# Delta stage: the carried terms of the second chunk from products between the chunks, in place of a state

### What does this kernel compute?

```python
def step(Sm, inp):                      # over the tokens of a sequence
    q_t, k_t, v_t, b_t, a_t = inp
    Sm = Sm * a_t[..., None, None]
    kv = jnp.einsum('bhk,bhkv->bhv', k_t, Sm)
    u = (v_t - kv) * b_t[..., None]
    Sm = Sm + k_t[..., None] * u[:, :, None, :]
    o = jnp.einsum('bhk,bhkv->bhv', q_t, Sm)
    return (Sm, o)
...
query, key = (l2_norm(query), l2_norm(key))
ctx, _ = gated_delta_rule(query, key, value, beta, alpha)
ctx = rms_norm(ctx.astype(jnp.float32), rms_w)
gate = jax.nn.silu(x @ w_gate.T)
return gate * ctx @ w_out.T
```

### Which lines change?

For each batch of the pair, TensorE multiplies the first chunk's keys by the second chunk's keys and queries (across), into bank_f, right after the products within the chunks. VectorE multiplies the result by the decays and writes it as kq_p, ahead of the step that starts the solver. With it, u0d gives the carried terms directly: the same products post_carry and post_o are made with u0d where the state stood. The transposed keys (two transpositions and a ScalarE copy), the state (two products and a ScalarE copy) and GpSimd's kq_p are gone. post_carry moves ahead, to where the state product was, and one of the four k steps of proj(1) moves from before g_step(1) to behind it. f_step(1) now waits for kq_p.

```diff
             def turn_tokens():
                 wait(pe, v_ready, 2 * (w + 1))
                 wait(pe, tok_copied, w)
                 wait(pe, y_added, 4 * (w - 1))
-                wait(pe, f64_taken, w)
...
+            def across():
+                wait(pe, f64_taken, w)
                 for e in range(2):
-                    mm = pe.transpose(bank_f[:, e * P:(e + 1) * P], qk[:, par, 1, e, 0:P], ident)
-                mm.then_inc(turned, 1)
+                    mm = pe.matmul(bank_f[:, e * 2 * P:(e + 1) * 2 * P].rearrange("p (m n) -> p m n", m=2),
+                                   qk[:, par, 1, e, 0:P], qk[:, par, :, e, P:2 * P], start=True, stop=True)
+                mm.then_inc(across_done, 1)
...
             def f_step(s):
                 if s == 1:
                     wait(pe, x_started, w + 1)
-                    wait(pe, tok_copied, w + 1)
+                    wait(pe, kq_p_made, w + 1)
...
-            def post_state():
+            def post_carry():
                 wait(pe, u0_made, w)
                 if solve:
                     wait(pe, qk_dec_made, w + 1)
                 else:
                     wait(pe, y_added, 4 * (w - 1))
                 for e in range(2):
-                    mm = pe.matmul(bank_m[0][:, e * VH * P:(e + 1) * VH * P], k_tok[:, oth, e, :],
-                                   u0d[:, e].rearrange("p j n -> p (j n)"), start=True, stop=True)
-                mm.then_inc(s_done, 1)
-
-            def post_carry():
-                wait(pe, s_copied, w)
-                wait(pe, kq_p_made, w)
-                for e in range(2):
                     for j in range(VH):
                         n = e * VH + j
-                        mm = pe.matmul(bank_m[1][:, n * P:(n + 1) * P], kq_p[:, oth, e, j, 1, :], state[:, e, j, :],
+                        mm = pe.matmul(bank_m[1][:, n * P:(n + 1) * P], kq_p[:, oth, e, j, 1, :], u0d[:, e, j, :],
                                        start=True, stop=True)
                 mm.then_inc(ks_done, 1)
...
-                        mm = pe.matmul(bank_n[e][:, at + P:at + 2 * P], kq_p[:, oth, e, j, 0, :], state[:, e, j, :],
+                        mm = pe.matmul(bank_n[e][:, at + P:at + 2 * P], kq_p[:, oth, e, j, 0, :], u0d[:, e, j, :],
                                        start=False, stop=True)
...
             if solve:
                 products()
+                across()
                 turn_tokens()
...
             if solve:
                 f_step(1)
             if post:
-                post_state()
-            if project:
-                proj(1, 1, 3)
+                post_carry()
+            if project:
+                proj(1, 1, 2)
             if solve:
                 g_step(1)
-            if post:
-                post_carry()
-            if project:
-                proj(1, 3, KC)
+            if project:
+                proj(1, 2, KC)
...
-                act.activation(k_tok[:, par].rearrange("p e n -> p (e n)"), bank_f[:, 0:2 * P], ACT.Copy)
...
-            if post:
-                wait(act, s_done, w)
-                act.activation(state[:].rearrange("p e j n -> p (e j n)"), bank_m[0][:, :], ACT.Copy).then_inc(s_copied, 1)
...
                 op.then_inc(qk_dec_made, 1)
                 gamma_ends()
+                wait(v, across_done, w + 1)
+                for e in range(2):
+                    op = v.tensor_tensor(kq_p[:, par, e],
+                                         bank_f[:, e * 2 * P:(e + 1) * 2 * P].rearrange("p (m n) -> p m n", m=2)[:, None].to_broadcast([P, VH, 2, P]),
+                                         decays(e)[:, :, S + 1:SPAN][:, :, None, :].to_broadcast([P, VH, 2, P]), ALU.mult)
+                op.then_inc(kq_p_made, 1)
                 wait(v, y_started, w + 1)
...
-                wait(g, qk_ready, 2 * (w + 1))
-                wait(g, decay_made, 2 * (w + 1))
-                for e in range(2):
-                    op = g.tensor_tensor(kq_p[:, par, e], qk[:, par, :, e, P:2 * P][:, None].to_broadcast([P, VH, 2, P]),
-                                         decays(e)[:, :, S + 1:SPAN][:, :, None, :].to_broadcast([P, VH, 2, P]), ALU.mult)
-                op.then_inc(kq_p_made, 1)
...
                 wait(g, yx_done, LOW * (w + 1))
-                wait(g, kq_p_made, w + 1)
```

More of the change, by code:

```diff
@@ L96, in delta_phase @@
         y_full = a.sb("y_full", [P, 2, 2 * VH * NC, P])
-        k_tok = a.sb("k_tok", [P, 2, 2, P])
         v_tok = a.sb("v_tok", [P, 2, 2, VH, NC, P])
@@ L106, in delta_phase @@
         u0d = a.sb("u0d", [P, 2, VH, P])
-        state = a.sb("state", [P, 2, VH, P])
         r1 = a.sb("r1", [P, 2, VH, P])
@@ L159, in delta_phase @@
         f64_done, f64_taken, g64_done, y64_made = sem("f64_done"), sem("f64_taken"), sem("g64_done"), sem("y64_made")
-        w0_done, u0_made, s_done, s_copied, ks_done, r1_made, w1_done, u1_made = (sem(n) for n in (
-            "w0_done", "u0_made", "s_done", "s_copied", "ks_done", "r1_made", "w1_done", "u1_made"))
+        w0_done, u0_made, across_done, ks_done, r1_made, w1_done, u1_made = (sem(n) for n in (
+            "w0_done", "u0_made", "across_done", "ks_done", "r1_made", "w1_done", "u1_made"))
         o_done, o_squared, den_made, rooted, inverted, o_normed = (sem(n) for n in (
@@ L240, in turn_tokens @@
                             at = (j * NC + c) * P
-                            pe.transpose(bank_n[e][:, at:at + P], v_t[:, j, e, c * P:(c + 1) * P], ident)
+                            mm = pe.transpose(bank_n[e][:, at:at + P], v_t[:, j, e, c * P:(c + 1) * P], ident)
+                mm.then_inc(turned, 1)
+            def across():
+                wait(pe, f64_taken, w)
                 for e in range(2):
-                    mm = pe.transpose(bank_f[:, e * P:(e + 1) * P], qk[:, par, 1, e, 0:P], ident)
-                mm.then_inc(turned, 1)
+                    mm = pe.matmul(bank_f[:, e * 2 * P:(e + 1) * 2 * P].rearrange("p (m n) -> p m n", m=2),
+                                   qk[:, par, 1, e, 0:P], qk[:, par, :, e, P:2 * P], start=True, stop=True)
+                mm.then_inc(across_done, 1)
             def f_step(s):
```

### What did one profiled run look like?

How to read it: one execution, slowest core, us unless ns; L and a number is a source line. 1 busy time by engine, 2 the same in 40 slices (tenths; PEclk the granted TensorE clock), 3 DMA queues, 4 the chain that set the end, 5 groups by cost and what they waited for, 6 DMA issues and landing times. The chain is left out here.

```text
span 2974.8 us, 81892 instructions
## 1 busy us (share of the span) xinstructions
PE 2807.7 (94%) x34646; PEld 1760.9 (59%) x34646; DVE 1748.0 (59%) x4940; ACT 1384.1 (47%) x3313; POOL 503.5 (17%) x626
## 2 busy tenths in 40 slices
PE   6999999999999999999998889999999999977999
PEld 3565656565656555555555566666666566654466
DVE  4555555555555555565656266666767667676533
ACT  3343434343433334343433166666666666664131
POOL 1221212121212121212121210102111010200020
PEclk8999999999999999999998899999999999998999
DMA  5010110101101101011011000000000000000441
GB/s 179 22 45 7 37 33 26 38 13 30 34 13 30 45 19 41 16 31 33 13 30 59 19 12 12 1 12 1 12 12 1 12 1 12 1 2 11 156 208 64
DMA packets 96922, 100.10 MB, mean 34 GB/s; under 512 B 38192, under 2 KB 84528, under 8 KB 95408
## 3 DMA queue, kind: packets, MB, share of 16 engines
q1 hardware_dynamic: 96400, 94.35, 10.0%
q0 software_dynamic: 160, 0.52, 0.0%
HBM read 90.01 MB, written 4.85 MB: 32 GB/s over the span
## 5 line engine op out<-in xcount | busy, mean ns | idle before, releaser
L201 PE MATMUL dr_p<-x_t,dr_w_g 128*128 128x512 f32 x1536 | 740.1, 609 | 11.0 <-DMA dr_w_g<-in_w_in 7.6
L1276 ACT ACTIVATE xa_probs<-xa_probs,xa_low 128x256 f32<-128x256 f32 x1024 | 436.6, 497 | 45.6 <-DVE xa_low L1428 43.6
L201 PEld LDWEIGHTS dr_p<-x_t,dr_w_g 128*128 128x128 f32 x1536 | 268.2, 191 | 226.5 <-issue 216.4
L1428 DVE CUSTOM_DVE_ANT_0 xa_probs<-xa_s,xa_mask 128x256 f32<-128x256 f32 x512 | 213.8, 418 | 263.0 <-PE xa_s L1187 263.0
L1200 PEld LDWEIGHTS xa_t<-ident,xa_probs 128*128 128x128 f32 x2048 | 223.2, 142 | 132.2 <-issue 79.1
L635 DVE SCALAR_TENSOR_TENSOR dr_acc<-dr_p,dr_taps,dr_acc 128x510 f32<-128x510 f32 (+2 forms) x384 | 284.9, 742 | 23.2 <-ACT dr_acc L493 15.2
L1200 PE MATMUL xa_t<-ident,xa_probs 128*128 128x128 f32 x2048 | 286.9, 281 | 7.7 <-DVE xa_probs_t L1437 6.0
L1282 ACT ACTIVATE xa_probs_t<-xa_t 128x512 f32<-128x512 f32 x256 | 152.8, 597 | 250.7 <-PE xa_t L1200 249.1
L1428 DVE CUSTOM_DVE_ANT_0 xa_probs<-xa_s,xa_zeros 128x256 f32<-128x256 f32 x512 | 214.4, 419 | 0.0
L1437 DVE COPY xa_probs_t<-xa_t 128x512 f32<-128x512 f32 x256 | 176.3, 689 | 43.4 <-PE xa_t L1200 29.4
L1215 PE MATMUL xa_o<-xa_probs_t,xa_val 128*32 128x128 f32 x4096 | 140.7, 278 | 44.6 <-DVE xa_probs_t L1437 24.8
(11 more groups left out here) (319 smaller groups left out, 4894.8 us busy)
## 6 DMA issues: line engine op xcount, KB each, us to landing
dr_alpha<-alpha_rows SPq DMA_DIRECT2D x64, 254.0 KB, 4.3
dr_w_g<-in_w_in SPq DMA_DIRECT2D x48, 256.0 KB, 5.7
dr_alpha<-alpha_rows SPq DMA_DIRECT2D x32, 256.0 KB, 5.5
ff_wide<-in_fw_qkv SPq DMA_DIRECT2D x8, 1024.0 KB, 14.6
x_t<-in_x_t SPq DMA_DIRECT2D x4, 1024.0 KB, 7.6
tokens<-in_x_tok SPq DMA_DIRECT2D x1, 4096.0 KB, 15.9
dr_wo_g<-in_w_out SPq DMA_DIRECT2D x8, 512.0 KB, 3.8
xa_ctx_b<-in_ctx_t SPq DMA_DIRECT2D x8, 512.0 KB, 3.8
```

The lines of the kernel that those rows point to most:

```text
L201: mm = pe.matmul(bank[:, :], w_g[:, k, m, :], x_t[:, k, 2 * S * batch:2 * S * (batch + 1)], start=(k == 0), stop=(k == KC - 1))
L1276: op = act.activation(at, at, ACT.Exp, bias=low[:, v % 3, i, kind:kind + 1], scale=-1.0)
L1428: op = dve.tensor_tensor_reduce(out=probs[:, v % 3, i, kind, :], in0=bank_s[i][:, kind * S:(kind + 1) * S], in1=mask[:, par, q, :] if kind ...
```

### How fast was the old version?

| | |
|---|---|
| time, median of 3 runs | 2974.13 us |
| profiled execution | 2976.63 us, span 2974.8 us |
| granted TensorE clock, mean | 0.982 |
| busy share: TensorE, VectorE, ScalarE, GpSimd | 94%, 59%, 47%, 17% |
| 900 to 1200 us (delta stage, clock 1.00), busy us: TensorE, VectorE, ScalarE, GpSimd | 295.23, 172.09, 116.98, 61.59 |
| 600 to 1200 us, TensorE waits listed | 7.5 us for the masked f_low, 1.2 us issue |

### What did the forecast say?

TensorE's issue time was taken to bound the delta stage: 0.33 us less a slot, about 10 us over 32 slots, plus 2 us in the last slot, predicting 2963 us, 8 times in 10 between 2957 and 2970 us.

### Faster or slower?

About level: a run takes 0.34% less time than it did.

The changed kernel took 2964.52 us (median of 16 runs, 2956.77 to 2971.01) against 2974.43 us for the kernel before (16 runs, 2970.6 to 2978.45): ratio 0.9966, 95% interval 0.9957 to 0.9975, or 9.9 us less, 7.4 to 12.8 us by the interval. The profiled execution took 2959.77 us, span 2958.0 us.

What follows compares the result with a forecast made beforehand.

Steps and rivals of the forecast that it cites:

- TensorE's issue time is what counts in the delta stage: Delta stage: TensorE is busy 295 of 300 us, so its own issue time per slot counts, unless the order opens waits.
- State product out, products between the chunks in: TensorE per slot: state product 0.97 us leaves, new products add 0.86 us; with transpositions (0.22 us) net 0.33 us less.
- the difference of 0.11 us: State product's excess over its records; if it comes back elsewhere, 32 slots gain only 7 us instead of about 10.
- The last slot: Last slot, nothing projected in between: state product and its copy leave a serial chain, estimated at 2 us.
- VectorE's new work fits: Two multiplications, 1.28 us, fit VectorE's 2.37 us idle gap before a transposition, so the solver starts no later.
- The strongest way to the other side: VectorE products don't fit; f_step(1) or f_step(2) makes TensorE wait some 0.6 us per slot: 2983 us; slower by over 0.2%: 0.07.
- The order: g_step(1) comes about 1 us sooner after f_step(1); carry and one projection step between still outlast mask(1).

### Why was the prediction right, and which terms were off?

The main cause: the change takes two transpositions of the keys out of TensorE's list, 0.22 us a slot, in a stage where TensorE's own list sets the time. Apart from 0.62 us ahead of the fourth step of the solver, the same in every kernel measured here, TensorE shows no wait in most of the steady slots (of the 12 in 600 to 1200 us one or two have another, of some 1 us). From the products of one slot to those of the next it took 50.05 us before and 49.83 us after (medians). It is counted here for 31 of the 32 slots: in the last one that solves, nothing is projected, and the stretch from the products to the solver's first step took 7.67 us before and 7.68 us after. So the transpositions give 6.8 us of the 9.9 us measured. Put back alone, they cost the changed kernel 6.3 us (2964.5 to 2970.8 us); taken out of the kernel before alone, they gave 8.6 us (2975.1 to 2966.5 us). The remainder is the state's product and copy in the last slot, a serial chain: 2.8 us by the trace. 6.8 + 2.8 = 9.6 us, inside the measured interval of 7.4 to 12.8 us.

One thing was not held equal. The granted clock, as a mean over the listed runs, was 0.9843 for the changed kernel (16 runs) and 0.9827 for the kernel before (28 runs). What part of the 9.9 us comes with the clock, no run separates. The length of a steady slot doesn't hang on it: the granted clock in 600 to 1200 us was 1.00 in both profiles.

Point by point:

- *TensorE's issue time is what counts in the delta stage.* Right. The steady slot took 50.05 us (median) in the two kernels with the transpositions and 49.83 us in the four without, and the stretch from the products to the solver's second step, f_step(2), 14.19 us with them and 13.97 to 13.98 us without, whatever the order, the state and the waits.
- *State product out, products between the chunks in.* Here a term was mis-sized, too large. The prediction took 0.97 us for the state product against 0.86 us for the new products and so counted 0.33 us a slot, 10 us in all; it named 7 us as the sum if the difference of 0.11 us came back. It came back, all of it. The group that stands right behind a block of 32x32 products (f_step and g_step of the solver) took about 0.1 us more in each of these places: the state product behind f_step(1) (0.97 us for records that take 0.86), and the carry behind g_step(1) (1.00 us, where eight records of this shape take 0.86 to 0.89 us elsewhere in the slot). After the change the carry stands behind f_step(1) and takes 0.99 us, and the four records of the projection stand behind g_step(1) and take 1.92 us, where they took 1.81 us before. With the carry moved back behind g_step(1), the projection's two records behind f_step(1) take 1.05 us instead of 0.96 us. There are as many such places as there were. So the exchange of the state for the products between the chunks gained TensorE nothing in a steady slot: 0.86 us for 0.86 us. The Trainium skill says in "TensorEngine Tiling (Array Packing)", under Key Properties, that changing the tiling mode drains TensorE. The trace agrees that the groups behind 32x32 blocks cost more, about 0.1 us each; that it is a drain no run here shows.
- *The last slot.* Right in kind, mis-sized the other way. The prediction put 2 us on the state product and its copy, which leave a serial chain there. From that slot's first product to the attention's first transposition the traces show 31.0 and 31.3 us in the two kernels that make the state and 28.2 to 28.3 us in the four that don't, so 2.8 us less for the change. Of these, 1.82 us lie between the state's start and the carry's. The other 1 us goes with TensorE's granted clock, a mean of 0.72 in that stretch before and 0.76 after (the carry's eight records, for one, span 2.08 us before and 1.39 us after); why it stayed low for longer with the state is not shown. By time the part is only bounded: with the two transpositions put back, the changed kernel was still 4.3 us faster than the kernel before (0.6 to 6.2 us by the interval).
- *VectorE's new work fits.* Right. The 1.28 us went into an idle time of 2.37 us, and 1.17 us were left. Made twice, the multiplications filled the idle time and still didn't move f_step(1), 8.74 us after the products; the one run of that kernel took 2957.3 us, inside the changed kernel's 2956.8 to 2971.0 us.
- *The strongest way to the other side*, a wait of 0.6 us at f_step(1) or f_step(2) in each slot, didn't come: neither has a wait in any steady slot between 600 and 1200 us. Nor has g_step(1), which comes 0.83 us sooner after f_step(1) (2.63 us against 3.46 us), where the prediction said about 1 us. f_step(1) even gained room. Before, it started 0.48 us after the solver's first transposition ended (904.02 + 0.45 to 904.95 us), after the change 1.10 us (897.69 + 0.45 to 899.24 us), because the new products stand ahead of it on TensorE and not on the chain from the products within the chunks.
- *The order.* The earlier place of the carry is no cause: moved back behind g_step(1), the kernel took 2966.3 us against 2964.5 us, with overlapping intervals and 5.22 us from f_step(1) to f_step(2), against 5.23 us.

That the predicted 2963 us lies 1.5 us from the measured 2964.5 us owes something to luck. The steady slots were counted at some 10 us and gave 6.8 us, the last slot at 2 us and gave 2.8 us, so the two errors partly cancelled, and 2963 us lies between the prediction's own sums of 10 + 2 and 7 + 2 us. The sum of 6.8 and 2.8 us gives 2964.5 us from the 2974.1 us measured before; that it meets the median so closely is chance too, since the interval is 5 us wide.

### What carries over to other kernels?

Where an engine issues without a break, price a change by start-to-start distances of its groups, and take the size of a group from a place where its neighbours are of the same tile shape; what a group pays for standing next to another shape belongs to the place and stays when the group leaves. Removing a wait or another engine's copy was worth something here only where the chain is serial: one slot of 32. An idle time ahead of a fixed wait on another engine is room for moved work, and doubling that work shows whether as much again would fit.

### What did the runs show of the hardware?

A transposition of 128x128 has a record of 0.27 us, and 0.38 us cover the pair, but it costs TensorE's list 0.11 us. The Trainium skill's "TensorE: Matmul & The Clock Gate", in its part on PE-mode transpose, gives some 275 ns in a kernel's context, for bf16. The records here, of fp32, agree with that at 0.27 us, yet the time that was gained by leaving two of them out is 0.22 us, not 0.55 us: the length of a record is not its price.

Unchanged code takes longer or shorter from one profile to the next by more than many changes are worth. From the last addition to the tokens to the end of the span the profiles have 1303.9 us (before), 1297.9 us (changed), 1302.9 us (transpositions back), 1301.1 us (carry back), 1299.6 us (before without transpositions) and 1299.0 us (multiplications twice). The clock goes with it: in the first two of these, the mean granted clock was 0.98 and 0.99. The spans of a pair of single profiles can't settle a difference of 0.3%; the start-to-start distances within a slot can, since most of them repeat to 0.01 or 0.02 us from slot to slot at a granted clock of 1.00.
